# The values' matmuls over four quarters of TensorE, across T's two PSUM banks; the exponential before the values' evictions; the input transposed in two lumps

### What is the reference?

```python
keys = einsum('bfe,eo->bfo', inputs, W_key); values = einsum('bfe,eo->bfo', inputs, W_Value)
querys = einsum('bfe,beo->bfo', inputs, W_Query_domains[domain_ids - 1])
scores = einsum('bihd,bjhd->bhij', q, k) / sqrt(HD)        # per head, HD = 32
out = einsum('bhij,bjhd->bihd', softmax(scores), v) + einsum('bfe,eo->bfo', inputs, W_Res)
out = relu(out)
out = (out - mean) * rsqrt(var + 1e-6) * gamma + beta       # over the 64 features, gamma and beta by domain
```

### Which lines change?

V's matmuls used two diagonal quarters of the 128 x 128 array, five pairs one after another. Now V takes both pair members' rows from either half of the partitions (`xsw` holds the halves swapped), so that pairs 0 to 2 run from rows 0 to 63 and pairs 3 and 4 from rows 64 to 127, each into both halves of the output: three rounds, two of them with four quarters. Pairs 0 to 2 land in the free end of T's first PSUM bank and pairs 3 and 4 in the start of T's second; T's eviction therefore waits for V as well (`v_mm`). On ScalarE the exponential now stands ahead of V's two evictions. The input is transposed in two lumps of five, not three of four, three and three; the second lump stands behind V on TensorE and is evicted at the end of the step.

```diff
--- before.py
+++ after.py
@@ -44,7 +44,9 @@
 HW_ = W // 2
 RING = 2 * NP
 ROUND = float(3 << 22)
-XT_LUMPS = [(0, 4), (4, 3), (7, 3)]
+XT_LUMPS = [(0, 5), (5, 5)]
+V_PAIRS = [(0, 1, 2), (3, 4)]
+V0, T1 = 512 - 3 * E, 512 + 2 * E
 BK_LUMPS = [(0, 3), (3, 3), (6, 4)]
 X_LOADS = [(0, 2), (2, 4), (4, 5)]
 X_LOAD_OF = [0, 0, 1, 1, 2]
@@ -123,18 +125,23 @@
         def sem(name):
             return ctx.enter_context(nc.semaphore(name))
 
-        ps_s, ps_pt, ps_v, ps_y, ps_bk, ps_xt = (
+        ps_s, ps_pt, ps_y, ps_bk = (
             ctx.enter_context(nc.psum_tensor(n, [P, 512], F32))
-            for n in ("ps_s", "ps_pt", "ps_v", "ps_y", "ps_bk", "ps_xt"))
-        ps_t2 = ctx.enter_context(nc.psum_tensor("ps_t2", [P, 2, 512], F32))
+            for n in ("ps_s", "ps_pt", "ps_y", "ps_bk"))
+        ps_t2 = ctx.enter_context(nc.psum_tensor("ps_t2", [P, 4, 512], F32))
         ps_t = ps_t2[:, 0, :]
 
-        a_banks = [(ps_t2[:, 1, :], ps_xt), (ps_y, ps_bk)]
+
+        ps_tv = ps_t2[:, :, :].rearrange("p a c -> p (a c)")
+        ps_xt = ps_t2[:, 2:4, :]
+        ps_v = ps_tv[:, V0:T1].rearrange("p (q e) -> p q e", e=E)
+
+        a_banks = [(ps_xt[:, 0, :], ps_xt[:, 1, :]), (ps_y, ps_bk)]
 
 
         ident = sb("ident", [P, P])
         perm_id = sb("perm_id", [P, P])
-        wv = sb("wv", [P, E])
+        wv = sb("wv", [P, 2, E])
         a_tab = sb("a_tab", [P, D, H, E])
         wres = sb("wres", [P, P])
         three2 = sb("three2", [P, 1])
@@ -258,8 +265,9 @@
                 for r in range(H):
                     h = r ^ s
                     c0 = r * E + s * HD
-                    sp.dma_start(wv[s * E:(s + 1) * E, r * HD:(r + 1) * HD],
-                                 w_v[:, h * HD:(h + 1) * HD]).then_inc(S["wvr_in"], 16)
+                    for k in range(2):
+                        sp.dma_start(wv[k * E:(k + 1) * E, s, r * HD:(r + 1) * HD],
+                                     w_v[:, h * HD:(h + 1) * HD]).then_inc(S["wvr_in"], 16)
                     sp.dma_start(wres[s * E:(s + 1) * E, c0:c0 + HD],
                                  w_res[:, h * HD:(h + 1) * HD]).then_inc(S["wvr_in"], 16)
             sp.dma_start(gb_sb[0:D, 0, :], ln_scale).then_inc(S["gb_in_s"], 16)
@@ -302,7 +310,7 @@
                                      ).then_inc(a_in[u], 16)
                     if "front" in on and u == 1:
 
-                        sp.wait_ge(S["xt_ev"], t // ITS * (ITS * 3))
+                        sp.wait_ge(S["xt_ev"], t // ITS * (ITS * 2))
                         sp.sem_inc(S["sp_go"], 1)
                         ge(sp, S["v_mm"], (t - 5) * U - 3)
                         load_x(t, 0)
@@ -637,7 +645,7 @@
                 last.then_inc(S["act_c"], 1)
 
             act.wait_ge(S["act_c"], 2 + D)
-            act.wait_ge(S["wvr_in"], 8 * 16)
+            act.wait_ge(S["wvr_in"], 12 * 16)
             act.sem_inc(S["setup_act"], 1)
             act.wait_ge(S["gdom_in"], 32)
             act.wait_ge(S["setup_dve"], 2)
@@ -645,16 +653,17 @@
             def x_out(t, g, on):
 
                 f0, nf = XT_LUMPS[g]
-                act.wait_ge(S["xt_mm"], t * 3 + g + 1)
+                act.wait_ge(S["xt_mm"], t * 2 + g + 1)
                 if "lag" in on and g == 0:
 
                     act.wait_ge(S["rt_mm"], (t - 5) * U)
                     act.wait_ge(S["t_mm"], (t - 5) * U)
                     for b in range(len(X_LOADS)):
                         act.wait_ge(xb_in[b], (t - 5) * 64)
+                xv = ps_xt[:, :, :].rearrange("p a (f q) -> p q (a f)", f=4)
                 nc.scalar.activation(
                     xt[:, bass.ds(t // ITS % 2 * NP, NP), bass.ds(t % ITS * FI + f0, nf)],
-                    ps_xt[:, 0:nf * NP].rearrange("p (f q) -> p q f", f=nf), ACT.Copy).then_inc(S["xt_ev"], 1)
+                    xv[:, 0:NP, 0:nf], ACT.Copy).then_inc(S["xt_ev"], 1)
 
             def square(k, s):
 
@@ -688,7 +697,7 @@
                     if "xt" in on and u == 1:
 
                         act.wait_ge(S["x_in"], (t + 1) * 32)
-                        ge(act, S["xt_mm"], t * 3)
+                        ge(act, S["xt_mm"], t * 2)
                         nc.scalar.activation(
                             xint[0:NP, :, :, :].rearrange("p f s e -> p s f e"), xin[0:NP, :, :, :], ACT.Copy
                         ).then_inc(S["xc_done"], 1)
@@ -703,30 +712,29 @@
                                              ).then_inc(S["rs0_done"], 1)
                     if "xt" in on and u == 3:
                         x_out(t, 0, on)
-                    if "xt" in on and u == 4:
-                        x_out(t, 2, on)
                     if "front" in on:
                         c, b = chunk(t, u), BUF3[u]
                         act.wait_ge(S["t_mm"], c + 1)
+                        ge(act, S["v_mm"], c)
                         ge(act, S["s_mm"], c - AGO3[u] + 1)
                         nc.scalar.activation(t_sb[:, b, :, :, :],
-                                             ps_t2[:, :, 0:HW_].rearrange("p r (q i) -> p q r i", q=PC),
+                                             ps_tv[:, 0:2 * T1].rearrange("p (r c) -> p r c", r=2)[:, :, 0:HW_].rearrange(
+                                                 "p r (q i) -> p q r i", q=PC),
                                              ACT.Copy).then_inc(S["t_ev"], 1)
-                    if "xt" in on and u == 3:
-                        x_out(t, 1, on)
                     if lagged(on, u, 1):
                         c, b = chunk(t, u, 1), (u - 1) % U
+                        act.wait_ge(S["sub_done"], c + 1)
+                        nc.scalar.activation(e_sb[0:TOK, b, :, 0:F], e_sb[0:TOK, b, :, 0:F], ACT.Exp
+                                             ).then_inc(S["e_exp"], 1)
                         act.wait_ge(S["v_mm"], c + 1)
                         ge(act, S["av_mm"], c - 4)
                         for s in range(2):
                             r = slice(s * E, s * E + F)
                             last = nc.scalar.activation(
-                                vbd[r, b, :, :, s, :],
-                                ps_v[r, 0:PC * E].rearrange("p (q h d) -> p q h d", q=PC, h=H), ACT.Copy)
+                                vbd[r, b, :, :, s, :], ps_v[r, :, :].rearrange("p q (h d) -> p q h d", h=H), ACT.Copy)
                         last.then_inc(S["v_ev"], 1)
-                        act.wait_ge(S["sub_done"], c + 1)
-                        nc.scalar.activation(e_sb[0:TOK, b, :, 0:F], e_sb[0:TOK, b, :, 0:F], ACT.Exp
-                                             ).then_inc(S["e_exp"], 1)
+                    if "xt" in on and u == 3:
+                        x_out(t, 1, on)
 
             over(act, {"first": (0, 1), "xt": XT, "front": FRONT, "seventh": (6, 7),
                        "lag": LAG, "y_full": (15, NI + 5), "ln": LN, "first ln": (12, 13)}, body)
@@ -771,9 +779,9 @@
             def x_turn(t, g):
 
                 f0, nf = XT_LUMPS[g]
-                ge(pe, S["xt_ev"], t * 3 + g)
+                ge(pe, S["xt_ev"], t * 2 + g)
                 for f in range(nf):
-                    last = nc.tensor.transpose(ps_xt[:, f * NP:(f + 1) * NP],
+                    last = nc.tensor.transpose(ps_xt[:, f // 4, f % 4 * P:f % 4 * P + NP],
                                                xint[0:NP, f0 + f, :, :].rearrange("p s e -> p (s e)"),
                                                ident[0:NP, 0:NP])
                 last.then_inc(S["xt_mm"], 1)
@@ -821,25 +829,28 @@
                                 t_sb[:, BUF3[b], q, :, :].rearrange("p r i -> p (r i)"),
                                 xbd[:, b, q, :, :].rearrange("p s j -> p (s j)"), start=True, stop=True)
                         last.then_inc(S["s_mm"], 1)
-                    if "xt" in on and u == 3:
-                        x_turn(t, 1)
                     if "front" in on:
 
                         for r, e in ((0, 0), (1, 1), (0, 1), (1, 0)):
                             k = slice(r * E, (r + 1) * E)
                             xs = xbd[k, u, :, e, :] if r == e else xsw[k, u, :, :]
-                            last = nc.tensor.matmul(ps_t2[e * E:(e + 1) * E, r, 0:HW_], a_sb[k, u, r ^ e, :], xs,
+                            last = nc.tensor.matmul(ps_tv[e * E:(e + 1) * E, r * T1:r * T1 + HW_], a_sb[k, u, r ^ e, :], xs,
                                                     start=True, stop=True)
                         last.then_inc(S["t_mm"], 1)
                     if lagged(on, u, 1):
 
                         b = (u - 1) % U
-                        for q in range(PC):
-                            for s in range(2):
-                                k = slice(s * E, (s + 1) * E)
-                                last = nc.tensor.matmul(ps_v[s * E:s * E + F, q * E:(q + 1) * E],
-                                                        xbd[k, b, q, s, :], wv[k, :], start=True, stop=True)
+                        for i in range(3):
+                            for r in range(2):
```

(12 more changed lines are left out.)

### What does the profiler show before the change?

The page is one execution under the profiler, slowest core; times in us unless marked ns, Lnnn a source line. Parts: engine busy times, 40 slices in busy tenths (PEclk is TensorE's granted clock), DMA queues, the critical chain, the costliest instruction groups (busy, mean ns, idle before and its releaser), DMA issues.

```text
span 8057.1 us, 332122 instructions
## 1 busy us (share of the span) xinstructions
PE 7541.8 (94%) x114183; PEld 6336.5 (79%) x114183; DVE 6243.0 (77%) x10883; ACT 6194.4 (77%) x12559; POOL 5754.3 (71%) x6421
## 2 busy tenths in 40 slices
PE   5999999999999999999999999999999999999995
PEld 4888788788888888888888888888888888888884
DVE  5677777777777777777777777777777777777776
ACT  2787777777777777777777777777777777777774
POOL 1477777777777777777777777777777777777777
PEclk8999999999999999999999999999999999999997
DMA  2455555555555555555555555555555555555553
GB/s 49 123 152 150 147 148 151 149 148 153 148 151 150 149 147 149 154 147 148 151 152 147 152 148 151 146 153 148 150 151 149 148 150 150 151 145 154 150 139 97
DMA packets 2028855, 1166.77 MB, mean 145 GB/s; under 512 B 1607056, under 2 KB 1945112, under 8 KB 2028819
## 3 DMA queue, kind: packets, MB, share of 16 engines
q1 hardware_dynamic: 1921107, 742.45, 36.7%
q0 software_dynamic: 107712, 423.86, 16.6%
HBM read 220.91 MB, written 216.28 MB: 54 GB/s over the span
## 4 chain that ended last, share of the span: by engine, by line
POOL 43%; issue 40%; DVE 8%; PE 5%; POOLq 2%; DMA 1%; ACT 1%; SPq 0%; DVEq 0%; ACTq 0%
POOL n_sb L380 12%; POOL o_sb L384 12%; DVE n_sb L579 6%; POOL e_sb L397 5%; POOL out_y L409 5%; POOL xin L368 4%; POOL nw L442 1%; PE ps_s L819 1%; POOL rstd L449 1%; POOL nw L444 1%; PE ps_y L800 1%; POOL gb_sb L429 1%; PE ps_t L831 1%; POOL x_idx L361 1%; PE ps_v L840 1%
## 5 line engine op out<-in xcount | busy, mean ns | idle before, releaser
L397 POOL TENSOR_TENSOR e_sb<-e_sb,sm 100x500 f32<-100x500 f32 x1650 | 1906.1, 1155 | 1409.5 <-DVE sm L593 1393.2
L819 PE MATMUL ps_s<-xbd,t_sb 128*100 128x100 f32 x16500 | 1856.9, 260 | 185.4 <-DMA xsw<-xt 131.0
L819 PEld LDWEIGHTS ps_s<-xbd,t_sb 128*100 128x100 f32 x16500 | 1586.9, 168 | 291.6 <-issue 216.4
L712 ACT ACTIVATE t_sb<-ps_t 128x500 f32<-128x500 f32 x1650 | 964.3, 584 | 897.5 <-PE ps_t L831 897.5
L605 DVE TENSOR_REDUCE mx<-ps_s 100x10 f32<-100x500 f32 x1650 | 1110.6, 673 | 494.5 <-PE ps_s L819 473.2
L723 ACT ACTIVATE vbd<-ps_v 50x320 f32<-50x320 f32 x3300 | 1418.4, 430 | 38.7 <-PE ps_v L840 19.2
L590 DVE TENSOR_REDUCE sm<-e_sb 100x10 f32<-100x500 f32 x1650 | 1104.9, 670 | 391.0 <-ACT e_sb L728 351.2
L840 PEld LDWEIGHTS ps_v<-wv,xbd 64*50 64x50 f32 x33000 | 1183.1, 124 | 241.1 <-issue 12.4
L800 PE MATMUL ps_y<-pt_sb,vbd 114*64 114x50 f32 x33000 | 1306.5, 226 | 0.0
L800 PEld LDWEIGHTS ps_y<-pt_sb,vbd 114*64 114x64 f32 x33000 | 1097.7, 138 | 211.8 <-issue 3.7
L728 ACT ACTIVATE e_sb<-e_sb 100x500 f32<-100x500 f32 x1650 | 1027.4, 623 | 262.8 <-DVE e_sb L610 228.9
(11 more groups left out here) (109 smaller groups left out, 9956.1 us busy)
## 6 DMA issues: line engine op xcount, KB each, us to landing
yst<-yt SPq DMA_DIRECT2D x330, 625.0 KB
xbd<-xt SPq DMA_DIRECT2D x1320, 125.0 KB
xsw<-xt SPq DMA_DIRECT2D x1320, 125.0 KB
a_sb<-a_tab SPq DMA_DIRECT2D x1650, 64.0 KB, 3.7
xbd<-xt SPq DMA_DIRECT2D x660, 62.5 KB
xsw<-xt SPq DMA_DIRECT2D x660, 62.5 KB
xin<-in_x,x_idx POOLq DMA_INDIRECT x660, 4.0
out_y<-o_sb,o_idx POOLq DMA_INDIRECT x660
```

The source lines that it names most:

```text
L397: nc.gpsimd.tensor_tensor(v, v, r, ALU.mult).then_inc(S["e_norm"], 1)
L819: last = nc.tensor.matmul(ps_s[0:TOK, q * TOK:(q + 1) * TOK], t_sb[:, BUF3[b], q, :, :].rearrange("p r i -> p (r i)"), xbd[:, b, q, :, :]. ...
```

### How long did it take before?

| quantity | before |
|---|---|
| time, median of 3 (lowest to highest) | 8062.55 us (8062.05 to 8069.32) |
| profiled execution: its time, its span | 8058.88 us, 8057.1 us |
| PE busy | 7541.8 us (94%) |
| PEld (weight loads, beside PE) busy | 6336.5 us (79%) |
| DVE / ACT / POOL busy | 77% / 77% / 71% |
| granted TensorE clock, mean share of full speed | 0.98 |

### Faster or slower?

The kernel now needs 1.2% more time.

| quantity | before | after |
|---|---|---|
| time, median (lowest to highest) | 8063.18 us (8062.05 to 8069.32) | 8160.66 us (8160.15 to 8162.02) |
| ratio, 95% interval | | 1.0120 (1.0102 to 1.0137) |
| span of the profiled execution | 8057.1 us | 8159.3 us |
| PE busy | 7541.8 us | 7125.8 us |
| PE not busy (span less busy) | 515.3 us | 1033.5 us |

What follows compares the result with a forecast made beforehand. TensorE was taken to bound most of a turn, except where scores wait for VectorE's subtraction in step u = 1. Loop cost 488 us less saving 343 us gave +145 us, near 8200 us, between 7850 and 8390.

Steps and rivals of the forecast that it cites:

- The lengthened loop: Scores wait for values' evictions, now behind the exponential; 1.48 us a turn, about 488 us over 330 turns.
- The prediction's rival: Layer-norm work falls earlier in the turn, the exponential no longer waits; near 7700 us; chance of faster 0.32.
- The saving in the values: On TensorE, three rounds replace five; about two fifths of 1219.4 us go, 488 us, 0.30 us a chunk.
- Where a shorter TensorE helps: Values' saving counted only in two steps where TensorE stays last, 0.60 us a turn; VectorE and ScalarE pace three.
- The input's wait: On TensorE, the input transposes' wait for their eviction goes: 143.7 us, 0.44 us a turn.
- T's wait for the values: T's eviction now waits for the values; claimed to cost little beside the lengthened loop, no size given.

### Why was the prediction right, and where its terms were off?

**The main cause.** The exponential in front of the values' evictions costs more than the rest of the change saves. With only that order put back, the changed kernel took 7840.01 us, 2.7% faster than before; with it, 8160.66 us, 1.2% slower. The other way round, the kernel before with only the order changed took 8443.28 us. So the order costs 321 us inside the change and 382 us alone. Through it the scores' matmuls wait for the values' evictions, 592.0 us in 462 waits, a wait that in the kernel before is 1.3 us in all; with the old order it is 1.8 us.

**The lengthened loop: right, but counted too often.** The prediction said that the scores would wait for evictions that stand behind an exponential that itself waits for the subtraction, and that in the step in which the subtraction already ended last they would come 1.48 us later. In the turn read, the scores of that step began 0.15 us after the subtraction's end before, and 1.51 us after it in the changed kernel: 1.36 us more. In the kernel before with only the order changed, the wait was 392.2 us in 265 places, 1.48 us each. So the price was right, and the count was not: the prediction put 488 us, one delay in each of 330 turns, though it had itself read that the scores waited for the subtraction in 243 turns. Inside the change the wait spread to the step before and the step after, and an earlier exponential gives something back: TensorE's wait for GpSimd's normalised exponential fell by 195 us.

**The way out that stayed shut.** The prediction's rival was that the layer norm would fall earlier in the turn, so that the exponential no longer waits. In the turn read after the change, a layer-norm product of 1.58 us still held VectorE right ahead of this step's maximum and subtraction, and over the whole run the scores waited in this step in 320 of 330 turns.

**The saving in the values: size too large.** Three rounds were to replace five and two fifths of 1219.4 us to go, 488 us. The busy time fell by 361 us, 30%. The four quarters did run together: four matmuls start within 0.02 us, and groups of starts follow one another by 0.056 us with two quarters and with four. What doesn't shrink is the 0.22 us that the last matmul runs, out of the values' 0.72 us a chunk; two fifths go from the other part alone.

**Where a shorter TensorE helps: right.** The prediction counted the saving in two of the five steps of a turn, and let the loop through VectorE and ScalarE set the pace in the other three. Sorted by step in the trace, the scores of the changed kernel waited in 274, 320 and 300 of 330 turns in three steps (65 times of the 274 for a DMA), and three times altogether in the other two.

**The input's wait: right.** The prediction gave 0.44 us a turn, 143.7 us. With the lump put back ahead of T, beside the old order, the kernel took 7959.34 us against 7840.01 us: 119 us.

**T's wait for the values: dismissed without a reason.** The prediction said that it costs little. Added alone to the kernel before, it cost 142 us: ScalarE takes its loop in order, so the evictions, the exponential and the input's eviction behind T's all slide. What it costs in the change as made is open. There the values are shorter and end about 0.33 us after T, not 0.54, and ScalarE stands 559.3 us for them ahead of T's eviction, not 1464.2. It wasn't measured, since without the wait T's eviction would read a bank that TensorE is writing. The Trainium skill, "PSUM — Partial Sum Buffer", section PSUM bank collisions raise a hardware error, tells to guard by bank and quadrant and not by address; no run here goes without that guard.

**The sum.** One path of measured kernels leads through the change: before 8061 us; T's wait for the values, 8204 (+142); the values in four quarters and two input lumps with the second ahead of T, 7959 (-244); the second lump behind the values, 7840 (-119); the exponential first, 8161 (+321). The prediction counted 343 us of saving; the two saving steps give 363. It counted 488 of cost; 142 and 321 make 463. So the sum came out at +145 us against +97 in part by luck. On the cost side the dismissed wait and the oversized loop term offset each other. On the saving side two steps of the 0.22 us that the values really lost would be 145 us, not 198; the 244 us of the path also hold a shorter wait of T's eviction and one input lump fewer, which weren't separated. (Along the path the total is +100 us; 97 us is against the runs of before beside the change.) The steps needn't add up the same in another order. The chances were 0.60 for slower and 0.08 for the same: the 97 us are slower beyond the spread of the runs, but with a margin of 2% they would be the same, and so would the 8200 us expected.

### What carries over to other kernels?

On an engine that runs in order, look at who waits for each of two neighbours before changing their places: an operation whose input comes late must not stand ahead of one whose result closes a loop to the busiest engine. When a saving on TensorE comes with a PSUM layout that shares banks, price the extra wait by adding it alone to the old kernel; here it cost 142 us in that kernel, which a busy table wouldn't have shown. When rounds are taken out of a chain of matmuls, scale the distance between their starts and leave the last one's run as it is: here two fifths of 0.56 us went, not of 0.74 us. And when a change bundles several edits, put each back by itself where it can be: here the whole lost 1.2%, and without the new order it gained 2.7%.

### What did the runs show of the hardware?

Four 64 x 64 quarters with float32 weights, a weight load for every matmul, did start together: four matmul starts lay within 0.02 us, and the next four came 0.056 us later. With two quarters there were two starts in the same 0.056 us. The values' busy time fell by 30% and not by 40%, because the last matmul's 0.22 us stayed.

A short idle stretch of TensorE was followed by half the clock in one stretch that was read. In the kernel before with T's eviction made to wait for the values, TensorE waited 2.13 us for a DMA ahead of the scores at 4008.06 us. Five windows of that kernel (window, us; busy of PE, PEld, DVE, ACT, POOL; granted clock, DMA share, GB/s):

```profile
4005.80:4008.00 2.20, 0.13 (x6) 0.00 (x1) 1.96 (x4) 2.12 (x5) 2.20 (x2) 1.00 0.48 114
4008.00:4009.00 1.00, 0.94 (x10) 0.96 (x10) 0.74 (x1) 0.00 (x0) 0.24 (x2) 1.00 0.22 66
4009.00:4011.50 2.50, 2.50 (x31) 1.93 (x30) 1.35 (x2) 0.14 (x1) 2.42 (x2) 0.54 0.45 103
4011.50:4012.50 1.00, 1.00 (x5) 0.72 (x5) 0.00 (x0) 0.99 (x3) 0.60 (x2) 0.50 0.77 166
4012.50:4014.00 1.50, 1.50 (x28) 1.32 (x27) 0.61 (x1) 1.45 (x4) 0.00 (x0) 0.96 0.55 152
```

TensorE did next to nothing for 2.20 us, then worked 0.94 of 1.00 us at the full clock. From 4009.00 on, busy throughout, it ran at about half, 0.54 and then 0.50, which is 1.2 GHz of 2.4, and from 4012.50 on it was nearly back at full speed. The residual matmuls in that stretch took 1.20 us where the next ones took 0.69. The mean clock over a whole span stayed between 0.971 and 0.985 in all these kernels. The highest, 0.985, is that of the kernels with 8203.54 and 7959.34 us, one slower and one faster than before, so the clock doesn't set the order told above; what it adds to a long wait wasn't measured.
